# Rotations behind the next choice of chunks, residuals stored un-normed, and A and B on GpSimd's queue, in an attention and expert layer

### Which function is being tuned?

```python
q, k, v = x @ wq.T, x @ wk.T, x @ wv.T          # 32 heads, 8 KV heads, 128 wide; rotary on q and k
scores = causal(q @ k.T / sqrt(128))
chunk_max = scores.reshape(..., n_chunks, 16).max(-1)
chosen = top_k(chunk_max, 8)                    # plus the first 128 and the latest 128 keys
attn = softmax(where(allowed, scores, NEG)) @ v
x1 = layernorm(x + attn @ wo.T)
G = softmax over the 16 largest of x1 @ Wr.T    # 64 experts of rank 16
h = (x1 @ A.T) * G
y = layernorm(x1 + 2 * h @ B)
```

### Which lines change?

There are three parts. A rotation that fell at the end of slot n is now issued after the choice of slot n+1. The residual is stored before its norm, as soon as the sum exists; mean and scale of each unit are kept, and ScalarE norms the residual in place after it has been loaded again, or where it still lies for the last two units, which now come first in the second half. The loads of A and B go from SyncE's queue to GpSimd's. Transposed copies are reordered to go with this.

```diff
     for n in range(NSTEP + 4):
         if n < NSTEP:
             dve_choose(v, t, s, n)
-        for j in _jobs_at(ROT_AT, n, 0, "KQ"):
+        for j in _jobs_at(ROT_AT, n - 1, 1, "KQ") + _jobs_at(ROT_AT, n, 0, "KQ"):
             dve_rope(v, t, s, ROPES[j], *JOBS[j][0:3], t.pp[j % 2], False)
         if 4 <= n < NSTEP + 4:
             dve_inverse(v, t, s, n - 4)
...
-        for j in _jobs_at(ROT_AT, n, 1, "KQ"):
-            dve_rope(v, t, s, ROPES[j], *JOBS[j][0:3], t.pp[j % 2], False)
...
+LAST = [6, 7, 0, 1, 2, 3, 4, 5]
...
-    t.yb = [t.Y[u % 4] if u < 6 else t.xz[u % 2] for u in range(NUNIT)]
+    t.yb = t.Y + t.xz + t.xz
...
+            if ch == 31 and u:
+                pe_ht(te, t, s, u - 1)
             if ch % 8 == 7 and u + 2 < NUNIT:
                 pe_x1t(te, t, s, u + 2, ch // 8)
-        if u:
-            pe_ht(te, t, s, u - 1)
...
     for u in range(NUNIT):
         for g in range(4):
+            if g == 3 and u:
+                act_ht(sc, t, s, u - 1)
             if u + 2 < NUNIT:
                 act_x1t(sc, t, s, u + 2, g)
             if g == 1 and u + 3 < NUNIT:
                 act_norm_b(sc, t, s, u + 3)
-            if g == 2 and u + 3 < NUNIT:
-                act_norm_f(sc, t, s, u + 3)
-        if u:
-            act_ht(sc, t, s, u - 1)
+        if u >= 3 and u + 3 > NUNIT:
+            act_norm_f(sc, t, s, u - 6)
...
-    for u in range(NUNIT):
-        k = NUNIT + u
+    for p in range(NUNIT):
+        k = NUNIT + p
+        y = t.yb[LAST[p]]
+        if p + 2 < NUNIT:
+            act_norm_f(sc, t, s, p + 2)
         act_sd(sc, t, s, k)
...
-def act_norm_f(sc, t, s, u):
-    sc.wait_ge(s["x1b_ok"], u + 1)
-    sc.activation(t.xz[u % 2][:], t.xz[u % 2][:], AF.Identity, bias=t.nmr[u % 2][:, 0:1],
-                  scale=t.rstd[u % 2][:, 0:1]).then_inc(s["x1f_ok"], 1)
+def act_norm_f(sc, t, s, p):
+
+    u = LAST[p]
+    if p < 2:
+        sc.wait_ge(s["x1b_ok"], u + 1)
+    else:
+        sc.wait_ge(s[f"y_in{u}"], 16)
+    sc.activation(t.yb[u][:], t.yb[u][:], AF.Identity, bias=t.nmr[u][:, 0:1],
+                  scale=t.rstd[u][:, 0:1]).then_inc(s["x1f_ok"], 1)
...
+    gp.wait_ge(s["cast"], 16 * 64)
+    for u in range(NUNIT):
+        pool_a(gp, t, s, u)
+    for k in range(4):
+        gp.dma_start(out=t.Bp[k][:], in_=t.abscr[8 + k]).then_inc(s[f"b_in{k}"], 16)
+    for k in range(4, 8):
+        pool_b(gp, t, s, k)
...
-def sp_x1(sp, t, s, u):
-
-    sp.wait_ge(s["x1f_ok"], u + 1)
-    sp.dma_start(out=t.x1scr[u * 128:(u + 1) * 128, :], in_=t.xz[u % 2][:]).then_inc(s["x1_out"], 16)
-    sp.wait_ge(s["x1_out"], 16 * (u + 1))
-    sp.dma_start(out=t.xz[u % 2][:], in_=t.xo[(u + 2) * 128:(u + 3) * 128, :]).then_inc(s[f"xz_in{u % 2}"], 16)
...
+def sp_out(sp, t, s, u):
+
+    sp.wait_ge(s["res_ok"], u + 1)
+    sp.dma_start(out=t.x1scr[u * 128:(u + 1) * 128, :], in_=t.xz[u % 2][:]).then_inc(s[f"x1_out{u % 2}"], 16)
+
+
+def sp_in(sp, t, s, u):
+
+    sp.wait_ge(s[f"x1_out{u % 2}"], 16 * (u // 2))
+    sp.wait_ge(s["x1b_ok"], u - 1)
+    sp.dma_start(out=t.xz[u % 2][:], in_=t.xo[u * 128:(u + 1) * 128, :]).then_inc(s[f"xz_in{u % 2}"], 16)
```

More of the change, by code:

```diff
@@ L178, in _transposes @@
     for u in range(NUNIT):
-        order += [("x", u + 2, g) for g in range(4) if u + 2 < NUNIT]
-        if u:
-            order.append(("h", u - 1, 0))
+        for g in range(4):
+            if g == 3 and u:
+                order.append(("h", u - 1, 0))
+            if u + 2 < NUNIT:
+                order.append(("x", u + 2, g))
     order.append(("h", NUNIT - 1, 0))
@@ L285, in _allocate @@
         t.eps = sb("eps", [128, 1], F32)
-        t.rstd = [sb(f"rstd{j}", [128, 1], F32) for j in range(2)]
-        t.nmr = [sb(f"nmr{j}", [128, 1], F32) for j in range(2)]
+        t.rstd = [sb(f"rstd{j}", [128, 1], F32) for j in range(NUNIT + 2)]
+        t.nmr = [sb(f"nmr{j}", [128, 1], F32) for j in range(NUNIT + 2)]
         t.R = sb("R", [128, 64], F32)
@@ L320 @@
     + ["wo_mm", "pc_mm", "w7_mm", "zd_ok", "za_ok"]
-    + ["res_ok", "bn_ok", "mv_ok", "eps_ok", "sd_ok", "rstd_ok", "nmr_ok", "x1b_ok", "x1f_ok", "x1_out", "tt_mm", "tt_ev"]
+    + ["res_ok", "bn_ok", "mv_ok", "eps_ok", "sd_ok", "rstd_ok", "nmr_ok", "x1b_ok", "x1f_ok", "x1_out0", "x1_out1", "tt_mm", "tt_ev"]
     + [f"a_in{j}" for j in range(8)] + [f"b_in{j}" for j in range(8)] + ["r_mm", "a_mm"]
@@ L554, in pe_program @@
                 ins.then_inc(s["a_mm"], 1)
+            if ch == 31 and u:
+                pe_ht(te, t, s, u - 1)
             if ch % 8 == 7 and u + 2 < NUNIT:
                 pe_x1t(te, t, s, u + 2, ch // 8)
-        if u:
-            pe_ht(te, t, s, u - 1)
-    for u in range(NUNIT):
+    for p, u in enumerate(LAST):
         te.wait_ge(s["tt_ev"], TT["h", u, 0] + 1)
         for dt in range(8):
-            k = 8 * u + dt
+            k = 8 * p + dt
             if k < 2:
@@ L722, in dve_program, with _slot @@
     _arrive(v, s, 2)
+def _slot(k):
+    return k if k < NUNIT else NUNIT + k % 2
 def dve_stats(v, t, s, k):
     v.wait_ge(s["bn_ok"], 8 * (k + 1))
+    if k >= 2:
+        v.wait_ge(s["nmr_ok"], k - 1)
+        v.wait_ge(s["sd_ok"], k - 1)
     v.bn_aggr(t.mv[k % 2][:], t.bns[:].rearrange("p a b -> p (a b)")).then_inc(s["mv_ok"], 1)
     v.wait_ge(s["sd_ok"], k + 1)
-    v.reciprocal(t.rstd[k % 2][:], t.sd[k % 2][:]).then_inc(s["rstd_ok"], 1)
+    if k >= NUNIT + 2:
+        v.wait_ge(s["y_ok"], k - NUNIT - 1)
+    v.reciprocal(t.rstd[_slot(k)][:], t.sd[k % 2][:]).then_inc(s["rstd_ok"], 1)
     v.wait_ge(s["rstd_ok"], k + 1)
-    v.tensor_scalar(t.nmr[k % 2][:], t.mv[k % 2][:, 0:1], t.rstd[k % 2][:, 0:1], -1.0,
+    v.tensor_scalar(t.nmr[_slot(k)][:], t.mv[k % 2][:, 0:1], t.rstd[_slot(k)][:, 0:1], -1.0,
                     ALU.mult, ALU.mult).then_inc(s["nmr_ok"], 1)
@@ L745, in dve_norm1 @@
         v.bn_stats(t.bns[:, c, :], xz[:, c * 512:(c + 1) * 512]).then_inc(s["bn_ok"], 1)
-    if u >= 2:
-        v.wait_ge(s["x1f_ok"], u - 1)
     dve_stats(v, t, s, u)
@@ L773, in dve_gates, with dve_norm2 @@
                     t.G[:].to_broadcast([128, 64, 16]), ALU.mult).then_inc(s["hg_ok"], 1)
[L776 to L782, removed]
+def dve_norm2(v, t, s, p):
+    y = t.yb[LAST[p]]
+    v.wait_ge(s["x1f_ok"], p + 1)
+    v.wait_ge(s["mv_ok"], NUNIT + p)
     for dt in range(8):
-        k = 8 * u + dt
+        k = 8 * p + dt
         part = y[:, dt * 512:(dt + 1) * 512]
@@ L789, in dve_norm2 @@
         v.bn_stats(t.bns[:, dt, :], part).then_inc(s["bn_ok"], 1)
[L790 to L794, removed]
+    dve_stats(v, t, s, NUNIT + p)
 def act_projected(sc, t, s, j):
@@ L869, in act_program @@
     sc.wait_ge(s["eps_ok"], 1)
-    for u in range(3):
-        act_last(sc, t, s, u)
+    act_last(sc, t, s, 0)
+    act_last(sc, t, s, 1)
     act_norm_b(sc, t, s, 0)
-    act_norm_f(sc, t, s, 0)
+    act_last(sc, t, s, 2)
+    act_norm_b(sc, t, s, 1)
     act_last(sc, t, s, 3)
-    act_norm_b(sc, t, s, 1)
-    act_norm_f(sc, t, s, 1)
     act_last(sc, t, s, 4)
@@ L880, in act_program @@
     act_last(sc, t, s, 5)
+    act_norm_b(sc, t, s, 2)
     act_last(sc, t, s, 6)
-    act_norm_b(sc, t, s, 2)
-    act_norm_f(sc, t, s, 2)
     for g in range(4):
@@ L901, in act_program @@
     act_ht(sc, t, s, NUNIT - 1)
-    for u in range(NUNIT):
-        k = NUNIT + u
+    for p in range(NUNIT):
+        k = NUNIT + p
+        y = t.yb[LAST[p]]
+        if p + 2 < NUNIT:
+            act_norm_f(sc, t, s, p + 2)
         act_sd(sc, t, s, k)
         sc.wait_ge(s["nmr_ok"], k + 1)
-        sc.activation(t.yb[u][:], t.yb[u][:], AF.Identity, bias=t.nmr[k % 2][:, 0:1],
-                      scale=t.rstd[k % 2][:, 0:1]).then_inc(s["y_ok"], 1)
+        sc.activation(y[:], y[:], AF.Identity, bias=t.nmr[_slot(k)][:, 0:1],
+                      scale=t.rstd[_slot(k)][:, 0:1]).then_inc(s["y_ok"], 1)
     _arrive(sc, s, 2)
@@ L917, in act_sd @@
     sc.wait_ge(s["mv_ok"], k + 1)
+    if k >= 2:
+        sc.wait_ge(s["rstd_ok"], k - 1)
     sc.activation(t.sd[k % 2][:], t.mv[k % 2][:, 1:2], AF.Sqrt, bias=t.eps[:, 0:1]).then_inc(s["sd_ok"], 1)
@@ L923, in act_norm_b @@
     sc.wait_ge(s["nmr_ok"], u + 1)
-    sc.activation(t.z[u][:], t.xz[u % 2][:], AF.Identity, bias=t.nmr[u % 2][:, 0:1],
-                  scale=t.rstd[u % 2][:, 0:1]).then_inc(s["x1b_ok"], 1)
-def act_norm_f(sc, t, s, u):
-    sc.wait_ge(s["x1b_ok"], u + 1)
-    sc.activation(t.xz[u % 2][:], t.xz[u % 2][:], AF.Identity, bias=t.nmr[u % 2][:, 0:1],
-                  scale=t.rstd[u % 2][:, 0:1]).then_inc(s["x1f_ok"], 1)
+    sc.activation(t.z[u][:], t.xz[u % 2][:], AF.Identity, bias=t.nmr[u][:, 0:1],
+                  scale=t.rstd[u][:, 0:1]).then_inc(s["x1b_ok"], 1)
+def act_norm_f(sc, t, s, p):
[6 more added lines that the diff above has]
+                  scale=t.rstd[u][:, 0:1]).then_inc(s["x1f_ok"], 1)
 def act_x1t(sc, t, s, u, g):
@@ L1047, in pool_wo, with pool_a, pool_b @@
     gp.dma_start(out=t.wo[k % 4][:], in_=t.wop[k]).then_inc(s[f"wo_in{k % 4}"], 16)
```

(31 more changed lines are left out.)

### What did one profiled run look like?

One profiled execution on the slowest core, in us unless ns is written; L12 is line 12 of the kernel. 1 busy time (PEld: TensorE's weight loads), 2 busy tenths in 40 slices (PEclk: granted clock), 3 DMA queues, 4 the chain that ended last, 5 costly groups with the idle time before them and its releaser, 6 DMA issues.

```text
span 2219.4 us, 42363 instructions; the slowest of 8 cores (2170.1 to 2219.4 us)
## 1 busy us (share of the span) xinstructions
PE 1935.6 (87%) x14136; PEld 1099.4 (50%) x14368; DVE 1168.0 (53%) x2269; ACT 639.5 (29%) x920; POOL 636.0 (29%) x1073
## 2 busy tenths in 40 slices
PE   3888889999999999999999981779999998877995
PEld 2444744754754844745745741434444443433442
DVE  0126777777777777777677772640000004453385
ACT  0113333333333333333333331320000004555132
POOL 4004444445354354454354441231111100000000
PEclk9999999999999999999999995889999999988998
DMA  9977779789688797787887779879999954861353
GB/s 167 170 122 97 109 114 127 115 119 128 110 126 115 114 131 115 118 127 116 119 120 114 118 101 79 190 147 158 136 137 135 165 102 133 309 261 75 146 234 152
DMA packets 424181, 303.41 MB, mean 137 GB/s; under 512 B 377248, under 2 KB 384416, under 8 KB 413216
## 3 DMA queue, kind: packets, MB, share of 16 engines
q1 hardware_dynamic: 386352, 182.71, 39.4%
q0 software_dynamic: 37616, 117.98, 39.3%
HBM read 297.99 MB, written 53.48 MB: 158 GB/s over the span
## 4 chain that ended last, share of the span: by engine, by line
PE 50%; DVE 18%; issue 12%; DMA 9%; ACT 8%; DVEq 1%; SPq 1%; POOL 1%; ACTq 0%; another core or an unknown queue 0%; POOLq 0%
PE pb L511 15%; DVE Cm L648 8%; PE pp L397 8%; ACT E L829 6%; PE pb L573 5%; PE pp L406 4%; DMA PT<-E 3%; PE pS L451 3%; DVE E L678 3%; PE po L472 3%; PE ph L551 2%; PE pp L401 2%; PE ps L367 2%; DVE pp L633 2%; DMA X<-xk 2%
## 5 line engine op out<-in xcount | busy, mean ns | idle before, releaser
L829 ACT ACTIVATE E<-pS,ngm 128x1024 bf16<-128x1024 f32 (+3 forms) x384 | 333.1, 898 | 823.4 <-DVE ngm L656 761.6
L406 PE MATMUL pp<-X,wb 128*128 128x512 bf16 x1920 | 461.6, 380 | 3.6 <-DMA wb<-wall 3.4
L678 DVE TENSOR_TENSOR E<-E,M 128x1024 bf16<-128x1024 bf16 (+1 forms) x320 | 302.8, 970 | 252.0 <-ACT E L829 251.9
L648 DVE TENSOR_REDUCE Cm<-pS 128x64 f32<-128x1024 f32 (+3 forms) x384 | 355.9, 950 | 32.2 <-PE pS L454 29.3
L511 PE MATMUL pb<-wo,OTr 128*128 128x512 bf16 x1537 | 341.8, 382 | 18.5 <-DMA wo<-wop 13.0
L406 PEld LDWEIGHTS pp<-X,wb 128*128 128x128 bf16 x1920 | 176.9, 97 | 179.2 <-issue 5.6
L511 PEld LDWEIGHTS pb<-wo,OTr 128*128 128x128 bf16 x1568 | 153.8, 98 | 206.2 <-issue 26.1
L451 PE MATMUL pS<-K,Q 128*128 128x512 bf16 (+1 forms) x534 | 162.8, 363 | 88.2 <-ACT E L829 80.1
L472 PE MATMUL po<-V,PT 128*128 128x129 bf16 x2304 | 180.9, 223 | 52.7 <-DMA PT<-E 34.3
L397 PE MATMUL pp<-wb,X 128*128 128x128 bf16 x3584 | 220.1, 219 | 0.3
L973 POOL TENSOR_TENSOR wm<-trib,M 128x128 bf16<-128x128 bf16 x224 | 87.7, 392 | 457.8 <-DVE M L660 457.5
(11 more groups left out here) (108 smaller groups left out, 1942.7 us busy)
## 6 DMA issues: line engine op xcount, KB each, us to landing
wb<-wall POOLq DMA_DIRECT2D x172, 256.0 KB, 5.0
wo<-wop POOLq DMA_DIRECT2D x32, 1024.0 KB, 32.5
X<-xk POOLq DMA_DIRECT2D x32, 512.0 KB, 77.3
xz<-xo SPq DMA_DIRECT2D x8, 2048.0 KB, 8.1
x1scr<-xz SPq DMA_DIRECT2D x6, 2048.0 KB, 11.6
Y<-x1scr SPq DMA_DIRECT2D x6, 2048.0 KB, 12.0
y<-Y SPq DMA_DIRECT2D x6, 2048.0 KB, 6.4
abscr<-ap POOLq DMA_DIRECT2D x32, 256.0 KB, 38.5
```

Source lines behind the costliest of these rows:

```text
L406: ins = te.matmul(bank[:], wq[:, at * 128:(at + 1) * 128], _own(t, x, ch), start=(ch == 0), stop=(ch == 31))
L648: v.tensor_reduce(t.Cm[:, a * 64:a * 64 + width // 16], t.pS[(HALF[n] + a) % 2][:, 0:width].rearrange("p (c k) -> p c k", k=16), AX.X, ALU ...
L678: v.tensor_tensor(part, part, t.M01[:, kt0 * 8:(kt0 + nt) * 8].to_broadcast([128, nt * 8, 16]), ALU.mult).then_inc(s["p_ok"], 1)
L829: sc.activation(t.E[k % 4][:, 0:width], t.pS[k % 2][:, 0:width], AF.Exp, bias=t.ngm[n % 2][:, 0:1], scale=SCALE).then_inc(s["exp_ok"], 1)
```

### How long did it take before?

| what | value |
|---|---|
| time, median of 3 (range) | 2207.2 us (2205.28 to 2214.51) |
| the profiled execution's own time | 2220.97 us |
| its span (slowest core, core 0) | 2219.4 us |
| spans of the eight cores | 2170.1 to 2219.4 us |
| busy: TensorE, VectorE, ScalarE, GpSimd | 87%, 53%, 29%, 29% of the span |
| TensorE busy in 400 to 800 us | 378.17 us of 400.00, granted clock 1.00 |
| TensorE busy in 1915 to 2035 us | 89.56 us of 120.00, granted clock 0.90 |
| TensorE busy in 2086 to 2197 us | 110.42 us of 111.00, granted clock 1.00 |

### What was predicted before the run?

The prediction took TensorE as nearly full in attention, losing time mainly to ScalarE's exponential, and a ring with a ScalarE pass as holding the experts' first half. 2207 - 36 - 19 = 2152 us, range 2122 to 2188.

### Faster or slower?

Faster: a run takes 2.7% less time than it did.

The changed kernel took 2149.4 us (median; 2146.17 to 2165.47) against 2210.86 us for the kernel before (2205.28 to 2217.51) beside it: a ratio of 0.973, with a 95% interval of 0.9683 to 0.9776. Timed again later it gave 2151.17 us and 0.9738 (0.9688 to 0.9788). Some executions ran at a lowered clock on some of their cores and took longer; the ratios, times and ranges given here leave these out.

The account below looks back on a forecast made before the run.

Parts of the forecast that it names:

- The exponential's waits hang on VectorE, and half of them go: Attention stage: rotation ahead of the choice delays the exponential; half of TensorE's 72.2 us of waits goes, about 36 us.
- The rotation fills a gap: Attention stage: after the choice, nearly every rotation falls in a gap where VectorE waits for the exponential anyway.
- The strongest way to a slower time: Projections wait for banks because rotations end about 2 us later: 1 us at 83 rotations, about 2235 us; slower 0.06.
- The first half of the expert network: Un-normed store takes one 3.80 us ScalarE pass per unit out of a ring: 16 to 25 us, taken as 19.
- the ring: Expert network's first half: statistics, norm, transposed copies, gate exponential, then VectorE's next unit, with the ScalarE pass in it.
- all four at 7.9 us: TensorE's four waits at the transposes in the expert network's first half, claimed to sit right behind the ScalarE pass.
- five units at 3.2 us: Expert network's first half: five units gaining roughly 3.2 us each, part of the 16 to 25 us.
- Moving the loads: Loads of A and B leave the place behind the stores; TensorE shows no wait for them, so nothing gained.
- the two main terms: Attention stage's exponential waits, 36 us, and the pass leaving the ring in the expert network's first half, 19 us.
- the sum of 55 us: The 36 us from the attention stage and 19 us from the expert network, taken off 2207 us.

### Why was the prediction right?

The main cause of the measured gain is the rotation's new place, between the next slot's choice and its mask. Moved alone it brought the kernel to 0.966 of before, and on another chip to 0.9798; the time up to the output projection fell from 1443.5 to 1392.3 us (median of the cores). Everything else in the change alone brought 0.9901. In one comparison on one chip the whole change stood at 0.9738 and the rotation alone at 0.9798; the median core of an execution took 2119.8 and 2136.6 us.

- *The exponential's waits hang on VectorE, and half of them go.* The mechanism was right and the share too small. TensorE's waits for the exponential fell from 72.2 to 17.8 us on the profiled cores, and from 80.1 to 22.4 us on core 1, not by half. Not all of it reached the end: on core 1 the stage became 39.4 us shorter for 57.7 us less waiting, while waits for transposed probabilities rose from 7.2 to 16.4 us and those for the output's copy from 7.0 to 9.4 us. By the median of the cores the stage was 22.3 and 47.7 us shorter in the two traces of the whole change, 51.2 and 43.8 us in those of the rotation alone. The term was put at 36 us.
- *The rotation fills a gap.* One slot's timeline shows it: the rotation begins at 647.19 and the exponential at 647.20 us, and the mask starts about 0.6 us after the exponential's end. VectorE's idle time ahead of the mask on core 1 agrees. It fell from 196.8 to 157.2 us with the rotation there, and stood at 191.2 us when the rotation came behind the mask. But the exponential's waits fell to 23.8 us in that place too: they go because the rotation leaves the place ahead of the choice. The gap matters because it lets the rotation end in time for those who need it.
- *The strongest way to a slower time: the late rotation holds up the projection's bank, 1 us at each of 83 rotations, 2235 us in all.* It does not in the change: on the profiled core waits of projections for rotations came to 1.0 us. But it lies one place further on. With the rotation behind the mask TensorE waited 60 us for rotations and the kernel took 1.002 of before. So the gain depends on both sides of the place.
- *The first half of the expert network: 19 us, since the in-place ScalarE pass leaves the ring.* By the stages that was too much: with everything but the rotation, last block and norm fell by 4.5 us and the first half by 9.5 us, and 3.2 us were lost behind, 10.8 us in all. The ratio of the slowest cores, 0.9901, would allow some 22 us (13 to 31), but the median core gained 11. The ring did become shorter by the pass, 26.5 to 23.4 us a unit. What the prediction misread is the waits at the transposes. It put all four at 7.9 us (the longest; together they are 30.2 us) and right behind the in-place pass. In the trace of before the longest ended at 1982.71 us, behind a copy and the bf16 norm of 1977.87 us; the in-place pass only began at 1982.46. Only the two other waits, 9.4 us in all, stood behind such a pass. The bf16 norm stays, and so did most of the waiting (39.6 us before, 27.0 us now). It also counted five units at 3.2 us where only the last three steps ran evenly at the ring's pace: three times 3.1 us are 9.3 us, near the 9.5 us measured with everything but the rotation (7.4 and 9.0 us in the two traces of the whole change). How much of the stages' gain is due to the reordered copies was not tried. The 3.2 us behind are, half each, the later start of the second half (the pause between A and B grew from 0.7 to 2.3 us, with a 1.7 us wait for the transposed copy of the unit that now comes first) and a later end after the last matmul (22.6 to 24.2 us). The end was later by 1.2 us with the loads' move alone too; why was not tried.
- *Moving the loads: nothing.* Right by the metric: alone 1.0007 (0.9976 to 1.0037). The median core took 2184.1 us against 2177.6 us, so if anything it cost a little. In the whole change A's last tile is waited for by 2.6 us.

So the mechanisms of the two main terms were right and their sizes off in opposite directions. That the sum of 55 us came out near the measured 61 us is in part luck.

### What carries over to other kernels?

Where an engine waits for another's answer once a round, put work that has slack into that wait: here it delayed the next step by at most about 0.6 us there, while ahead of the question it stood in the ring with its whole 1.47 us. The place has two edges, and the second one, who needs the moved result and when, has to be read from the trace as well: here one place further gave everything back. And when a pass leaves a ring, expect its part of the ring times the steps in which the ring is the limit, not the sum of the waits seen beside it. Before such a wait is put down to a pass, see in the timeline that the pass ends before the wait does.

### What did the runs show of the hardware?

Moving the loads of A and B from SyncE's to GpSimd's queue changed who lands first, and by the metric nothing else. In the kernel with that move alone, on core 1, the median from issue to landing fell from 8.2 to 6.6 us for A's tiles and rose from 14.8 to 19.8 us for B's and from 8.6 to 10.1 us for the residual's loads. On all cores A fell (8.2 to 9.8 us before, 6.5 to 8.3 after) and B rose (14.0 to 16.7, then 17.4 to 21.8).

The waits for transposed probabilities come and go between executions of one kernel. The two traces of the whole change differ by 25.4 us up to the output projection (1421.2 and 1395.8 us, medians of the cores), more than all of the change but the rotation brought in the stages (10.8 us). TensorE's waits for transposed probabilities have medians of 24.0 and 11.9 us over the cores of these two traces, so they account for about half of that difference; the other half was not traced. On the slowest core of the first a single such wait took 23.1 us.
